# Cross attention with a 4-bit-coded feed-forward block: mask sums scaled on ScalarE, other w3 chunks, a bank of its own for the last quarter, new orders

### What is the reference?

```python
def nf4_quant_dequant(w):
    flat = w.reshape(-1, 64)
    absmax = jnp.max(jnp.abs(flat), axis=1, keepdims=True)
    normalized = flat / jnp.where(absmax == 0, 1.0, absmax)
    bounds = (NF4_CODE[:-1] + NF4_CODE[1:]) * 0.5
    idx = jnp.searchsorted(bounds, normalized)
    return (NF4_CODE[idx] * absmax).reshape(w.shape)

# 32 heads of 128, 8 key/value heads; x (8, 128, 512), ctx (8, 128, 512)
q, k, v = projections of layernorm(x), ctx, ctx;  q, k = rmsnorm(q), rmsnorm(k)
x = x + softmax(q @ k.T / sqrt(128) + mask) @ v @ o_proj_w.T
z = layernorm(x)
x = x + (silu(z @ dq(w1).T) * (z @ dq(w2).T)) @ dq(w3).T
```

### What was edited?

Six halves of mask sums (chunks 9, 10 and 15) are scaled on ScalarE, block by block out of PSUM, the other 14 on VectorE as before. The w3 chunks get other sizes, both lanes other members and another order, and chunk 12 instead of 14 is normalized on ScalarE. The last quarter of the down product goes to the bank of `turn_ps`, and the final addition is split into three quarters and one quarter. The loads and all ticks of AT are new; the two small norm weights are loaded first, and the pieces of the first slab are entries of their own. Of AT only three entries are shown.

```diff
@@ -118,7 +118,7 @@
 CHUNK = 2 * D
 W3_ROWS = D // P
 W3_COLS = W3_ROWS * F
-W3_BLOCKS = [16, 13, 14, 14, 15, 14]
+W3_BLOCKS = [16, 14, 15, 16, 11, 14]
 W3_AT = [BLK * sum(W3_BLOCKS[:i]) for i in range(len(W3_BLOCKS) + 1)]
 W3_CHUNKS = len(W3_BLOCKS)
 CHUNKS = TILES + W3_CHUNKS
@@ -135,90 +135,92 @@
 
 
 
-MASK_LANE = [9, 10, 2, 0, 3, 4, 12, 8, 14, 16]
-CHAIN_LANE = [1, 11, 6, 5, 7, 13, 15]
-NORM_ON_ACT = [11, 14, 15]
+MASK_LANE = [9, 1, 4, 5, 3, 12, 13, 2, 10, 15]
+CHAIN_LANE = [0, 14, 6, 7, 8, 11, 16]
+NORM_ON_ACT = [11, 12, 15]
+SCALE_ON_ACT = [6, 7, 9, 10, 11, 15]
 NORM_PARTS = 4
 NF_RING, MASK_RING, COUNT_RING, CHAIN_RING, CODE_BANKS = 5, 4, 4, 4, 3
 TERM_STEP = [0, 1, 2, 4, 5, 8, 9]
-LOADS = [('chunk', 9), ('ctx', 0), ('slab', 0), ('chunk', 10), ('chunk', 1), ('chunk', 11), ('x', 0), ('slab', 1),
-         ('small', 0), ('chunk', 0), ('slab', 2), ('slab', 3), ('chunk', 14), ('chunk', 13), ('chunk', 2),
-         ('mask', 0), ('slab', 4), ('chunk', 3), ('chunk', 7), ('chunk', 12), ('slab', 5), ('slab', 6), ('slab',
-         7), ('slab', 8), ('slab', 9), ('chunk', 4), ('slab', 10), ('chunk', 6), ('slab', 11), ('slab', 12),
-         ('chunk', 8), ('slab', 13), ('chunk', 5), ('chunk', 16), ('chunk', 15), ('slab', 14), ('slab', 15),
-         ('slab', 16), ('slab', 17), ('slab', 18), ('slab', 19)]
+LOADS = [('small', 0), ('chunk', 9), ('ctx', 0), ('x', 0), ('chunk', 0), ('first_slab', 0), ('first_slab', 1),
+         ('first_slab', 2), ('first_slab', 3), ('slab', 1), ('slab', 2), ('slab', 3), ('chunk', 1), ('slab', 4),
+         ('chunk', 12), ('slab', 5), ('chunk', 4), ('slab', 6), ('mask', 0), ('chunk', 3), ('chunk', 13),
+         ('chunk', 16), ('slab', 7), ('chunk', 5), ('chunk', 11), ('slab', 8), ('chunk', 8), ('chunk', 14),
+         ('slab', 9), ('slab', 10), ('chunk', 6), ('chunk', 7), ('chunk', 15), ('slab', 11), ('slab', 12),
+         ('slab', 13), ('slab', 14), ('slab', 15), ('slab', 16), ('chunk', 10), ('chunk', 2), ('slab', 17),
+         ('slab', 18), ('slab', 19)]
 AT = {
...
-    "add_attention": [670],
...
-    "down": [[791, 793, 795], [797, 799, 801], [803, 810, 812], [813, 814, 815]],
...
-    "scale_sum": [[46, 50], [103, 106], [205, 208], [272, 274], [362, 364], [468, 471], [580, 583], [643, 646], [699, 701], [792,
-        796]],
...
+    "add_attention": [619],
...
+    "down": [[773, 776, 793], [795, 798, 801], [804, 807, 813], [815, 817, 818]],
...
+    "scale_act": [[74, 82], None, None, None, None, None, None, None, [732, 738], [794, 797]],
+    "scale_dve": [None, [160, 162], [246, 249], [345, 348], [425, 428], [540, 543], [593, 596], [655, 657]],
...
-        down_ps = attn_ps
+        down_ps = [attn_ps, attn_ps, attn_ps, turn_ps]
...
+        def wait_sum_scaled(eng, a, half):
+
+            if MASK_LANE[a] in SCALE_ON_ACT:
+                eng.wait_ge(scaled_act, 1 + rank("scale_act", a, half))
+            else:
+                eng.wait_ge(scaled_dve, 1 + rank("scale_dve", a, half))
+
         def wait_scaled(eng, c, half):
 
             if c in MASK_LANE:
-                eng.wait_ge(mask_scaled, 2 * MASK_LANE.index(c) + half + 1)
+                wait_sum_scaled(eng, MASK_LANE.index(c), half)
             else:
                 eng.wait_ge(chained, SUM_STEPS * (CHAIN_LANE.index(c) + 1))
 
...
-                if n == 0:
-                    for k in range(KT):
-                        sp.dma_start(slab[:, 0, k * D:(k + 1) * D], slabs[0, :, k * D:(k + 1) * D]).then_inc(first_slab_in[k], 16)
-                else:
-                    sp.dma_start(slab[:, n % SLAB_RING, :], slabs[n, :, :]).then_inc(slab_in[n % SLAB_RING], 16)
...
+                elif kind == "first_slab":
+                    sp.dma_start(slab[:, 0, n * D:(n + 1) * D], slabs[0, :, n * D:(n + 1) * D]).then_inc(first_slab_in[n], 16)
...
-                        wait(pe, mask_scaled, 2 * a + h - CODE_BANKS + 1)
+                        before = 2 * a + h - CODE_BANKS
+                        if before >= 0:
+                            wait_sum_scaled(pe, before // 2, before % 2)
...
+                if r == W3_ROWS - 1 and quad == 0:
+                    pe.wait_ge(h_done, QUADS)
                 for t in quad_tiles(quad):
                     rows = tile_rows(t)
-                    mm = pe.matmul(down_ps[:, r * P:(r + 1) * P], hT[0:rows, t, :], w3T[0:rows, t, r * P:(r + 1) * P],
+                    mm = pe.matmul(down_ps[r][:, r * P:(r + 1) * P], hT[0:rows, t, :], w3T[0:rows, t, r * P:(r + 1) * P],
...
+            def scale_act(a, h):
+
+                if h == 0:
+                    act.wait_ge(half_summed, a + 1)
+                else:
+                    act.wait_ge(mask_used, MASKS * (a + 1))
+                c, (lo, hi) = MASK_LANE[a], halves(MASK_LANE[a])[h]
+                for b in range(lo, hi, BLK):
+                    ins = act.activation(chunk_ap(c)[:, b:b + BLK], code_bank(a, h)[:, b - lo:b - lo + BLK], ACT.Copy,
+                                         scale=safe[:, c, b // BLK:b // BLK + 1])
+                ins.then_inc(scaled_act, 1)
...
-            def scale_sum(a, h):
+            def scale_dve(a, h):
 
                 if h == 0:
                     dve.wait_ge(half_summed, a + 1)
@@ -854,7 +879,7 @@
                     dve.wait_ge(mask_used, MASKS * (a + 1))
                 c, (lo, hi) = MASK_LANE[a], halves(MASK_LANE[a])[h]
                 dve.tensor_tensor(blocks(chunk_ap(c)[:, lo:hi]), blocks(code_bank(a, h)[:, 0:hi - lo]),
-                                  spread(safe[:, c, :], lo, hi), ALU.mult).then_inc(mask_scaled, 1)
...
+            y_rows, x_rows = (t.rearrange("p (c r) -> p r c", r=W3_ROWS) for t in (y_sb, x_sb[:, :]))
+            last = W3_ROWS - 1
+            dve.wait_ge(down_ready, last)
+            dve.tensor_tensor(y_rows[:, 0:last, :], x_rows[:, 0:last, :],
+                              down_ps[0][:, 0:last * P].rearrange("p (r c) -> p r c", r=last), ALU.add).then_inc(y_done, 1)
             dve.wait_ge(down_ready, W3_ROWS)
-            dve.tensor_tensor(y_sb.rearrange("p (c r) -> p r c", r=W3_ROWS), x_sb[:, :].rearrange("p (c r) -> p r c", r=W3_ROWS),
-                              down_ps[:, :].rearrange("p (r c) -> p r c", r=W3_ROWS), ALU.add).then_inc(y_done, 1)
+            dve.tensor_tensor(y_rows[:, last, :], x_rows[:, last, :], down_ps[last][:, last * P:], ALU.add).then_inc(y_done, 1)
```

More of the change, by code:

```diff
@@ L150 @@
-AT = {
-    "absmax": [59, 26, 114, 134, 292, 417, 313, 216, 357, 1, 17, 38, 211, 252, 100, 439, 420],
-    "add_attention": [670],
-    "add_mask": [[7, 13, 16, 19, 24, 28, 33, 36], [67, 70, 75, 81, 85, 88, 92, 96], [143, 152, 156, 180, 183, 186, 191, 193],
[3 rows of a table removed]
-    "chain": [[82, 95, 97, 109, 118, 122, 127, 141, 150, 158, 162, 168, 173, 181, 190], [247, 255, 277, 281, 287, 308, 316,
[5 rows of a table removed]
[L163 to L174, removed]
-    "down": [[791, 793, 795], [797, 799, 801], [803, 810, 812], [813, 814, 815]],
[L176 to L201, removed]
-    "scale_sum": [[46, 50], [103, 106], [205, 208], [272, 274], [362, 364], [468, 471], [580, 583], [643, 646], [699, 701], [792,
-        796]],
[L204 to L221, removed]
@@ new lines @@
+AT = {
+    "absmax": [20, 66, 484, 126, 105, 196, 265, 289, 219, 2, 457, 175, 200, 131, 230, 298, 141],
+    "add_attention": [619],
+    "add_mask": [[8, 12, 16, 21, 38, 53, 56, 71], [92, 94, 103, 120, 124, 149, 152, 155], [186, 213, 217, 220, 222, 227, 233,
[3 rows of a table added]
+    "chain": [[40, 43, 49, 51, 57, 60, 63, 68, 76, 79, 87, 93, 100, 109, 183], [272, 277, 294, 305, 311, 313, 320, 325, 341,
[5 rows of a table added]
+    "copy_oT": [188, 250, 322, 379, 432, 491, 547, 595],
+    "copy_pT": [176, 237, 293, 363, 420, 480, 535, 586],
+    "copy_q": [121, 151, 185, 291, 357, 405, 467, 523],
+    "copy_qT": [132, 191, 247, 306, 375, 429, 490, 541],
+    "copy_v": [70, 99],
+    "count_chain": [[36, 39, 45, 48, 52, 54, 62], [266, 268, 280, 283, 288, 295, 300], [314, 319, 346, 352, 388, 391, 397], [412,
+        417, 438, 441, 499, 505, 519], [528, 537, 550, 558, 604, 608, 614], [625, 638, 654, 658, 690, 696, 701],
+        [708, 711, 721, 724, 754, 763, 767]],
+    "count_mask": [[7, 9, 13, 18, 22, 25, 31], [86, 90, 106, 110, 112, 118, 128], [134, 138, 143, 148, 169, 180, 198], [221, 223,
[3 rows of a table added]
+    "down": [[773, 776, 793], [795, 798, 801], [804, 807, 813], [815, 817, 818]],
+    "exp": [158, 216, 273, 337, 400, 456, 514, 569],
+    "gate_or_up": [[[652, 656, 669, 671], [675, 679, 680, 684]], [[None, None, None, None, 697, 702, 705, 709], [None, None, None,
+        None, 712, 715, 730, 734]], [[None, None, None, None, None, None, None, None, 736, 741, 752], [None,
+        None, None, None, None, None, None, None, 759, 770, 787]]],
+    "hidden": [688, 740, 790],
+    "key_weight": [1],
+    "layer_norm": [[11, 15, 27], [621, 626, 639]],
+    "mask_of_one": [6, 84, 136, 240, 335, 416, 529, 581, 641, 731],
```

(55 more changed lines are left out.)

### What did one profiled run look like?

How to read it: one execution, slowest core, us unless ns; L and a number is a source line. 1 busy time by engine, 2 the same in 40 slices (tenths; PEclk the granted TensorE clock), 3 DMA queues, 4 the chain that set the end, 5 groups by cost and what they waited for, 6 DMA issues and landing times.

```text
span 226.5 us, 3190 instructions; the slowest of 8 cores (220.5 to 226.5 us)
## 1 busy us (share of the span) xinstructions
PE 205.6 (91%) x1016; PEld 123.2 (54%) x1016; DVE 196.5 (87%) x341; ACT 186.2 (82%) x404; POOL 30.5 (13%) x33
## 2 busy tenths in 40 slices
PE   0199999999799999999997999949999999999993
PEld 0034446445355565564543656515554569997993
DVE  0749999999979999999799999999699999999601
ACT  7384999999989999999979999897999699660030
POOL 1000320030500020400602005830000100000000
PEclk9999999999999999999999999995999999999999
DMA  5899999838900875704988045040000000000001
GB/s 136 195 318 306 300 259 315 264 107 224 331 0 3 277 279 187 278 3 153 274 227 347 3 187 187 0 159 29 0 0 0 0 3 1 4 0 0 3 0 46
DMA packets 7024, 30.61 MB, mean 135 GB/s; under 512 B 992, under 2 KB 1632, under 8 KB 4576
## 3 DMA queue, kind: packets, MB, share of 16 engines
q1 hardware_dynamic: 7008, 30.41, 42.1%
HBM read 30.15 MB, written 0.26 MB: 134 GB/s over the span
## 4 chain that ended last, share of the span: by engine, by line
PE 64%; DMA 10%; DVE 8%; ACT 7%; SPq 5%; POOL 3%; issue 3%; POOLq 0%; DVEq 0%; ACTq 0%
PE code_ps L471 19%; PE attn_ps L549 9%; PE proj_ps L511 8%; DMA kn_sb<-in_knw 5%; DMA slab<-in_slabs 5%; PE attn_ps L604 4%; PE turn_ps L457 3%; PE proj_ps L591 3%; PE s_ps L591 3%; PE turn_ps L591 3%; POOL var_sb L1032 3%; PE wT_ps L457 2%; PE s_ps L542 2%; PE s_ps L530 2%; SPq L421 2%
## 5 line engine op out<-in xcount | busy, mean ns | idle before, releaser
L471 PE MATMUL code_ps<-masks,ident_s 128*128 128x512 f16 (+2 forms) x300 | 70.7, 380 | 10.8 <-DVE masks L838 10.4
L670 ACT ACTIVATE mask_counts<-w_nat 128x1024 int16<-128x1024 f32 (+2 forms) x70 | 68.9, 1047 | 10.6 <-DVE w_nat L831 8.5
L471 PEld LDWEIGHTS code_ps<-masks,ident_s 128*128 128x128 f16 x300 | 29.8, 100 | 47.3 <-issue 20.2
L682 ACT ACTIVATE chain_counts<-w_nat 128x1024 int16<-128x1024 f32 (+2 forms) x49 | 49.3, 1052 | 2.4 <-DVE w_nat L831 1.5
L846 DVE TENSOR_SCALAR masks<-mask_counts 128x1024 int16<-128x1024 int16 (+2 forms) x70 | 27.3, 406 | 5.8 <-PE code_ps L471 4.0
L511 PE MATMUL proj_ps<-slab,xT 128*128 128x512 f32 x64 | 30.7, 597 | 1.6 <-DMA slab<-in_slabs 1.6
L549 PE MATMUL attn_ps<-slab,ctx_sb 128*128 128x512 f32 x64 | 29.4, 592 | 0.0
L1032 POOL TENSOR_TENSOR var_sb<-ssq,hd_eps 128x4 f32<-128x4 f32 x10 | 16.3, 1625 | 97.8 <-ACT sq_sb L706 97.8
L812 DVE TENSOR_REDUCE amax<-w_nat 128x16 f32<-128x1024 f32 (+3 forms) x17 | 20.0, 1174 | 10.2 <-DMA w_nat<-in_wff 10.2
L870 DVE TENSOR_SCALAR term<-chain_counts 128x1024 f32<-128x1024 int16 (+2 forms) x35 | 22.9, 668 | 0.0
L511 PEld LDWEIGHTS proj_ps<-slab,xT 128*128 128x128 f32 x64 | 11.4, 190 | 12.4 <-issue 9.2
(11 more groups left out here) (88 smaller groups left out, 323.1 us busy)
## 6 DMA issues: line engine op xcount, KB each, us to landing
slab<-in_slabs SPq DMA_DIRECT2D x19, 1024.0 KB, 7.2
w_nat<-in_wff SPq DMA_DIRECT2D x12, 512.0 KB, 9.0
w_nat<-in_wff SPq DMA_DIRECT2D x3, 448.0 KB, 9.8
slab<-in_slabs SPq DMA_DIRECT2D x4, 256.0 KB, 10.1
w_nat<-in_wff SPq DMA_DIRECT2D x1, 480.0 KB, 10.5
w_nat<-in_wff SPq DMA_DIRECT2D x1, 416.0 KB, 7.9
ctx_sb<-in_ctxT SPq DMA_DIRECT2D x1, 256.0 KB, 8.9
x_sb<-in_x SPq DMA_DIRECT2D x1, 256.0 KB, 10.8
```

The lines of the kernel that those rows point to most:

```text
L471: mm = pe.matmul(code_bank(a, h)[:, 0:hi - lo], ident_s[:, s, :], masks[:, n % MASK_RING, lo:hi], start=(i == 0), stop=(i == MASKS - 1 and ...
L670: act.activation(mask_counts[:, n % COUNT_RING, 0:chunk_cols(c)], chunk_ap(c), ACT.Relu, bias=bias, scale=scale)\
L682: act.activation(chain_counts[:, n % CHAIN_RING, 0:chunk_cols(c)], chunk_ap(c), ACT.Relu, bias=bias, scale=scale)\
```

### How long did it take before?

| | before |
|---|---|
| median of 3 runs | 226.52 us (225.97 to 227.13) |
| profiled execution | 228.36 us |
| span of its slowest core, shown here | 226.5 us (cores: 220.5 to 226.5) |
| TensorE busy (PE) | 205.6 us, 91% |
| VectorE busy (DVE) | 196.5 us, 87% |
| ScalarE busy (ACT) | 186.2 us, 82% |
| add_mask products, PE L471 | x300, 70.7 us |
| mean granted TensorE clock | 0.985 of full |

### Faster or slower?

Run time went down by 1.5%.

The changed kernel takes 223.43 us in the median against 226.82 us before, measured side by side, a ratio of 0.985, 95% interval 0.981 to 0.989. Some executions of any of these kernels run some per cent longer, with a lower clock on the cores of one die (after the change one of four, 244.93 us), and the ratios here leave such executions out. The profiled execution took 223.04 us; its slowest core has a span of 221.2 us.

A forecast was written before the change was run, and what follows sets the result against it. The prediction took TensorE to bound the kernel, busy 205.60 of 226.50 us. Its terms, 0.9 - 0.4 - 0.7 - 2.5 = -2.7 us, gave 223.8 us, with a range of 219.5 to 229.0 us.

The forecast's parts named there:

- The step that failed: Between 150 and 170 us: a 3.16 us softmax wait goes with the old order, winning back 2.5 us, clock included.
- The start: At the first loads: two small loads ahead of chunk 9, 0.43 us each with a gap, make the first mask 0.9 us later.
- The end: At the last add: it covers 128 columns instead of 512, 1.07 us down to some 0.35, so 0.7 us less.
- The mask products: In the mask lane on TensorE: 40 w3 blocks instead of 41, about 0.4 us less.
- The helpers' terms: VectorE loses 3.9 us of scalings; ScalarE gains 11.4 us for 43 blocks, less 1.1 us; none by itself on TensorE's path.
- The feared case: ScalarE's added 10.3 us delays counts or softmax copies; TensorE waits some 5 us more, clock falls, about 229 us; slower: 0.28.

### Why was the prediction right, and where it was not?

The forecast was 223.8 us, 1.2% less than before; measured were 223.43 us, a ratio of 0.985 [0.981, 0.989]. At this size "faster" and "the same" lie close together; the prediction gave them 0.55 and 0.17. The time came out right, but two terms were too small on opposite sides, one shows in no row, and one step of the reasoning does not hold. That the sum is within 0.4 us is in part luck.

**The main cause** is the order of the work as a whole, with the loads, the lanes and the w3 chunk sizes that belong to it. With only these, and neither the scalings on ScalarE nor the split end, the kernel took 223.88 us, a ratio of 0.984 [0.980, 0.988]: the full gain. It is won between 120 and 180 us, where TensorE's idle time on the late cores (the four of eight whose first product comes 0.8 to 1.9 us after that of the others) falls from 5.1 to 1.35 us, and the clock, lowered on most cores before, stays up. Stretches of the kernel before on its late core 0, then of the kernel after on its slowest core, columns as length, PE, PEld, DVE, ACT, POOL, clock, DMA share, GB/s:

```profile
150.00:180.00 30.00, 26.04 (x122) 14.21 (x123) 29.51 (x51) 28.10 (x55) 0.99 (x2) 1.00 0.09 36
180.00:200.00 20.00, 19.71 (x172) 18.69 (x170) 19.46 (x31) 17.23 (x22) 0.00 (x0) 1.00 0.01 2
200.00:215.00 15.00, 15.00 (x121) 12.97 (x120) 11.01 (x15) 2.12 (x6) 0.00 (x0) 1.00 0.01 2
```

```profile
150.00:180.00 30.00, 30.00 (x166) 18.71 (x165) 29.85 (x50) 29.98 (x49) 1.17 (x2) 1.00 0.00 1
180.00:200.00 20.00, 20.00 (x156) 16.85 (x155) 19.86 (x29) 19.96 (x47) 0.00 (x0) 1.00 0.00 1
200.00:215.00 15.00, 15.00 (x129) 13.87 (x128) 12.01 (x18) 9.45 (x25) 0.00 (x0) 1.00 0.01 2
```

Before, TensorE stood idle for 4 us from 150 to 180 us with VectorE full, and ScalarE was nearly empty from 200 us on. After, all three are full up to 200 us. The attention sum is added at 165.5 us (core 7), where it was at 174.6 us (core 0) and 176.7 us (core 2), and the gate and up products begin at 172.6 us in place of 183.2 and 185.4 us. That TensorE has this work to fill the stretch is what the traces suggest; no run moved the end of attention by itself.

**The step that failed: one wait, which the new order would drop, for 2.5 us.** The prediction read a 3.16 us wait for the softmax at 150 us as the thing to be won back. Three changes to the kernel before tested that:

- With TensorE given other products during this wait, the ratio to the kernel before was 0.9951 [0.9926, 0.9976], 1.1 us. Waits of 0.83 and 1.82 us took its place; the second is for ScalarE's copy of the transposed softmax, which stood behind three counts. Idle time from 120 to 180 us fell by 1.0 us only, and the records of single cores with a mean clock under 0.995 from 86 of 112 to 2 of 56.
- With that copy also put ahead of two of the counts, TensorE waited 1.92 us for ScalarE's next copy, and the ratio was 1.002 [0.998, 1.006].
- With all three copies clear of the counts, a wait of 2.03 us stood 12 us later, idle time from 120 to 180 us was 4.8 us against 5.1 us, and the ratio was 0.998 [0.995, 1.001].

So no single place in the order was at fault: with VectorE and ScalarE nearly full there, each repair moved the idle time on. The new order as a whole saved 3.7 us of idle time in the same stretch, more than the one wait, and about 1.1 us of matmuls at the lower clock besides.

**The start was under-sized.** The small loads ahead of chunk 9 were put at 0.9 us. The first product is 1.06 us later on the slowest core (11.45 against 10.39 us), but the new order also idles more later on: up to 120 us the late cores idle 14.6 us against 12.2 us, so 2.4 us are lost. With the small loads put behind `x` the time was 222.89 us, about 0.5 us less by the medians, with a ratio of 0.980 [0.976, 0.984] to the kernel before, whose interval overlaps that of the change. Idle time up to 120 us fell only to 14.2 us, so the order itself, and not these loads, holds most of the loss.

**The end was right.** Forecast were 0.7 us; the addition behind the last product went from 1.07 to 0.38 us. On the kernel before with its middle waits filled, the split bank and addition changed the ratio from 0.998 to 0.994, and in another pair from 1.002 to 0.999.

**The mask products show no gain.** Forecast were 0.4 us, for one block fewer. The rows of the slowest cores, 70.7 and 70.2 us, seem to bear it out, but core 2 before ran a part of them at the lower clock. On cores 0 and 4 before, at full clock, they took 69.4 and 69.1 us, and on the late cores after 69.9 to 70.4 us.

**The helpers' terms were right in their place and off in size.** The 43 blocks scaled on ScalarE cost 9.1 us and not 11.4 us: out of PSUM a block took 0.21 us, while the normalizing row, from SBUF to SBUF, from which the forecast came, took 0.26 us. VectorE's scalings lost 3.6 us, forecast 3.9 us. Neither shows on TensorE's path: with all scalings on VectorE again the kernel took 223.87 us, a ratio of 0.9845. The feared case, ScalarE's 10 us of extra work holding up its copies, did not come: of the 9.1 us on core 7, 3.4 us lie before 60 us, 3.4 us between 180 and 200 us, 2.4 us from 200 us on, and none in between.

**The clock.** In the kernel before, TensorE was idle from 150 to 152 us on two cores alike; on core 2 the granted clock was then 0.50, the 1.2 GHz level, until past 158 us, and on core 0 it stayed full. The Trainium skill, "TensorE: Matmul & The Clock Gate", Part 1, states that the array's clock is gated by how busy the array has been recently, and tells of the ramp at a kernel's start that its point varies from run to run for one kernel. The trace agrees: the same wait lowered the clock on core 2 and not on core 0. After the change none of 24 core records is under 0.995; in three close variants of it (scalings on VectorE, these with the old end, small loads later) 11 of 120 are.

What stays open: which part of the new order, loads, lanes or chunk sizes makes the stretch from 120 to 180 us whole; how the 1.1 us of the filled wait divide between clock and idle time; and why the products of `ctx` with the slabs are busy some 2.2 us less.

### What carries over to other kernels?

When three engines are each near 90% busy, do not price a single wait in the trace at its length; fill it alone and measure, which here gave 1.1 us for 3.16 us. Look in the same stretch at whether the engine that released it has free time (ScalarE and VectorE had almost none) and where in the kernel it has (ScalarE from 200 us on, 2.12 us busy of 15). In this kernel the whole gain came with a new order of all engines, after which the feed-forward products begin 11 to 13 us earlier; that this is how it was won is likely and not shown. Read the window table of all cores before pricing a wait: before and after the change a core that starts late ended last, and in the variant with later small loads a core that started early and had a clock of 0.992 did. And compare busy times only between cores at the same clock: the slowest cores showed 0.5 us less of mask products where cores at full clock show none.

### What did the runs show of the hardware?

- In these runs the lower clock was a matter of chance per core and run, and it followed waits of TensorE. In the kernel before, 86 of 112 core records are under 0.995; with the 3.16 us wait cut into pieces of 0.83 and 1.82 us, 2 of 56; with waits of 0.78 and 1.92 us within 5 us of each other, 43 of 88 (on core 0 TensorE was busy 2.08 of the 4 us up to 160 us, and the granted clock was 0.62 in the 4 us that followed; core 5 of the same profile, with waits of 0.78 and 1.93 us, kept a mean clock of 1.0).
- In one profile of the kernel before, the late cores with the lower clock had spans 1.1 to 2.1 us longer: 225.5 and 226.5 us at a mean clock of 0.990 and 0.985, against 224.4 us on two cores at 0.998.
- Scaling a 128x64 block out of PSUM on ScalarE took 0.21 us each in a row (9.1 us for 43), and a 128x512 half on VectorE 0.666 us, so for the eight blocks of a half ScalarE takes 1.7 us and VectorE 0.67 us.
- Four cores of a chip have their first product 1.0 to 1.9 us later than the other four (9.65 to 10.39 us against 8.47 to 8.62 us in the kernel before, where VectorE's first work waits for the first chunk until 6.58 us on core 2 and 4.67 us on core 3), and which four differs between profiles (0, 2, 4, 6 before; 1, 2, 5, 7 after).
